# Expert gates applied to the experts' output rows instead of their hidden rows

**Profile.** The page is one execution under the profiler, slowest core; times in us unless marked ns, Lnnn a source line. Parts: engine busy times, 40 slices in busy tenths (PEclk is TensorE's granted clock), DMA queues, the critical chain, the costliest instruction groups (busy, mean ns, idle before and its releaser), DMA issues.

```text
span 827.0 us, 16161 instructions
## 1 busy us (share of the span) xinstructions
PE 740.6 (90%) x5740; PEld 581.7 (70%) x5740; DVE 642.0 (78%) x1346; ACT 440.3 (53%) x881; POOL 443.4 (54%) x379
## 2 busy tenths in 40 slices
PE   6965698869699989999989999898899999999997
PEld 4753354346468766788777888686678878888987
DVE  6857499788778899987999897989989795543342
ACT  4964487745544533564545556634447344554442
POOL 6000000000567666798678977766878786543343
PEclk9997799989899999999999999999999999999999
DMA  8859354846132111110111111110212211000000
GB/s 266 219 149 340 85 173 121 265 129 225 31 105 71 36 31 52 50 43 26 40 39 40 39 40 39 35 32 27 85 39 97 77 26 53 1 26 1 27 27 26
DMA packets 65722, 66.79 MB, mean 81 GB/s; under 512 B 13078, under 2 KB 54363, under 8 KB 65388
## 3 DMA queue, kind: packets, MB, share of 16 engines
q1 hardware_dynamic: 64972, 60.37, 24.7%
q10 hardware_dynamic: 672, 5.41, 1.8%
HBM read 51.41 MB, written 13.11 MB: 78 GB/s over the span
## 4 chain that ended last, share of the span: by engine, by line
PE 46%; DVE 17%; issue 10%; POOL 3%; ACT 1%; DVEq 0%; POOLq 0%; ACTq 0%
PE bank L1335 9%; PE bank L1128 7%; PE bank L1129 6%; PE bank L1130 6%; PE bank L1323 4%; DVE d_acc L1944 3%; PE bank L1269 3%; PE bank L1281 3%; DVE d_xc L1961 2%; DVE d_y L1981 2%; PE bank L1396 2%; DVE d_zs L1954 1%; PE bank L1397 1%; PE bank L1398 1%; POOL d_steps L1757 1%
## 5 line engine op out<-in xcount | busy, mean ns | idle before, releaser
L1944 DVE SCALAR_TENSOR_TENSOR d_acc<-bank,cw,d_acc 128x504 f32<-128x504 f32 (+2 forms) x192 | 140.8, 733 | 37.3 <-ACT d_acc L1546 32.2
L1716 POOL TENSOR_TENSOR d_steps<-d_da_s,tri 128x1024 fp32r<-128x1024 f32 x64 | 125.1, 1955 | 28.2 <-DVE d_da_s L1906 28.2
L1737 POOL TENSOR_TENSOR d_yg<-d_y,d_zs 128x512 f32<-128x512 f32 x64 | 84.2, 1316 | 83.7 <-DVE d_y L1981 83.6
L1335 PE MATMUL bank<-w_out,d_yg 128*128 128x256 f32 x512 | 128.1, 393 | 0.0
L1335 PEld LDWEIGHTS bank<-w_out,d_yg 128*128 128x128 f32 x512 | 92.4, 190 | 14.4
L1728 POOL TENSOR_TENSOR d_M<-d_decay,d_G 128x512 f32<-128x512 f32 x64 | 88.4, 1381 | 24.7 <-PE bank L1323 12.3
L1757 POOL TENSOR_TENSOR d_steps<-d_th,d_steps 128x256 fp32r<-128x256 f32 x72 | 53.0, 759 | 72.2 <-ACT d_steps L1641 70.2
L1546 ACT ACTIVATE d_acc<-bank,cb,cw 128x512 f32<-128x512 f32 x64 | 49.7, 777 | 77.4 <-PE bank L1130 77.4
L1703 POOL MEMSET d_gate<- 128x4 f32 x1 | 0.1, 111 | 166.3 <-POOLq L341 166.3
L1128 PE MATMUL bank<-XA,w_in 128*128 128x512 f32 x164 | 70.0, 427 | 11.0 <-DVE d_acc L1944 10.1
L1747 POOL TENSOR_TENSOR d_accq<-d_accq,d_ysq 128x512 f32<-128x512 f32 x60 | 79.2, 1321 | 0.1
(11 more groups left out here) (316 smaller groups left out, 1849.1 us busy)
## 6 DMA issues: line engine op xcount, KB each, us to landing
cr<-in_ctx_dram SPq DMA_DIRECT2D x32, 512.0 KB, 5.1
d_w_tile<-w_low SPq DMA_DIRECT2D x64, 256.0 KB, 2.6
w_raw<-in_L_attn_W_in_dram ACTq DMA_DIRECT2D x2, 2128.0 KB, 16.2
w_low<-a_ct SPq DMA_DIRECT2D x16, 256.0 KB, 4.4
w_in<-e_pair SPq DMA_DIRECT2D x16, 256.0 KB, 3.9
e_pair<-a_ct SPq DMA_DIRECT2D x9, 256.0 KB, 2.8
X<-in_x_dram SPq DMA_DIRECT2D x4, 512.0 KB, 7.8
distances<-a_ds SPq DMA_DIRECT2D x16, 128.0 KB, 3.4
```

What stands on the lines that cost most here:

```text
L1335: mm = pe.matmul((p_o0, p_o1)[t // 2][:, half(t)], lhsT=yg[:, i % 2, P * t:P * t + P], rhs=w_out[:, c, :], start=(c == 0 and t % 2 == 0), ...
L1716: pool.tensor_tensor(steps[:, i % 2], da_s[:, g % 2, :, 2 * c:2 * c + 2].rearrange("p q (h o) -> p q h o", o=1).broadcast_to([P, 2 * GT, 2 ...
L1737: pool.tensor_tensor(yg[:, i % 2], y1[:, i % 2], zs[:, i % RING], ALU.mult).then_inc(sm["yg_done"], 1)
L1944: ins = v.scalar_tensor_tensor(a, p_x[:, :].rearrange(AL, t=T)[:, :, 0:T - back], cw[:, i % CT, k:k + 1], a, ALU.mult, ALU.add)
```

**Timings so far.**

| what | value |
|---|---|
| time, median of 3 runs | 828.93 us (827.65 to 830.71) |
| profiled execution, its own time | 828.83 us |
| its span | 827.0 us |
| granted TensorE clock, mean | 0.965 |
| busy over the span: TensorE | 740.6 us (90%) |
| VectorE | 642.0 us (78%) |
| ScalarE | 440.3 us (53%) |
| GpSimd | 443.4 us (54%) |
| busy from 697.5 to 823.6 us (126.1 us): TensorE | 121.89 us |
| VectorE, ScalarE, GpSimd there | 50.66, 59.38, 52.85 us |

**Reference program.**

```python
x = x + xattn(ctx_1024, layernorm(x))       # time-warped alignment
x = x + mamba2(layernorm(x), ...)
x = x + ffn(layernorm(x), ...)

def ffn(x, ...):                            # E = 8 experts, D = 256, H = 128
    scores = sigmoid(x @ gate_W) * route_scale
    topk_scores, topk_idx = top_k(scores, 2)
    topk_w = topk_scores / topk_scores.sum(-1, keepdims=True)
    gate_full = einsum('bsk,bske->bse', topk_w, one_hot(topk_idx))
    h = gelu(einsum('bsd,edh->bseh', x, W1) + b1)
    y = einsum('bseh,ehd->bsed', h, W2) + b2
    expert_out = einsum('bse,bsed->bsd', gate_full, y)
    shared = gelu(x @ Ws1 + bs1) @ Ws2 + bs2
    return expert_out + shared
```

**Patch.** The hidden rows are no longer multiplied by gates, and the matmuls that spread the gates are gone, with the selector table, its making on GpSimd and its copy on ScalarE. Upper halves come from a second Gelu of the same bank for every expert. Every step's output is a sum of its own, in one of two bank pairs by turns. VectorE adds each to X, the shared expert's as it is, an expert's in a fused multiply-add with its gate as a scalar of the partition. The gates are kept in two buffers, and the transposes of the later groups use the two banks that held the spread gates.

```diff
                 def hidden(j):
...
-                    elif (j - 2) % EN == 0:
+                    else:
                         pe.wait_ge(sm["h_up"], j - 1)
-                    else:
-                        pe.wait_ge(sm["h_done"], (j - 2) // EN * E + (j - 2) % EN)
...
-                def spread_gate(j):
...
-                    pe.matmul((p_o0, p_o1)[k % 2][:, :], lhsT=sel[:, order[n], :], rhs=gT[:, g % 2, :], start=True,
-                              stop=True).then_inc(sm["gb_mm"], 1)
...
                 def down(j):
                     g, n = divmod(j, EN)
+                    if j >= 2:
+                        pe.wait_ge(sm["f_acc"], 2 * (j - 1))
+                    elif j:
+                        pe.wait_ge(sm["ssq_out"], NG)
+                    else:
                         pe.wait_ge(sm["xd_done"], LAST)
                         pe.wait_ge(sm["e_done"], LAST)
...
-                        o = sums[g % 2][t // 2][:, half(t)]
+                        o = sums[j % 2][t // 2][:, half(t)]
...
-                        pe.matmul(o, lhsT=x[0], rhs=w[:, 0], start=False, stop=False, skip_group_check=True)
+                        pe.matmul(o, lhsT=x[0], rhs=w[:, 0], start=(n > 0 and t % 2 == 0), stop=False, skip_group_check=True)
...
-                    ins = act.activation(th[:, j % 2], psum[:, :], ACT.Gelu, bias=b)
-                    if n == 0:
-                        up_free(j)
-                        act.activation(hh_up[:, j % 2], psum[:, :], ACT.Gelu, bias=b).then_inc(sm["h_up"], 1)
-                    else:
-                        ins.then_inc(sm["h_done"], 1)
+                    act.activation(th[:, j % 2], psum[:, :], ACT.Gelu, bias=b)
+                    if j >= 2:
+                        act.wait_ge(sm["f_mm"], 2 * (j - 1))
+                    else:
+                        act.wait_ge(sm["seg"], LAST)
+                    act.activation(hh_up[:, j % 2], psum[:, :], ACT.Gelu, bias=b).then_inc(sm["h_up"], 1)
...
-                def gated(j):
...
-                    v.tensor_tensor(th[:, j % 2], th[:, j % 2], (p_o0, p_o1)[k % 2][:, :], ALU.mult).then_inc(sm["hg_done"], 1)
-
-                def add_experts(g):
+                def add_expert(j):
+                    g, n = divmod(j, EN)
                     for b in range(2):
-                        v.wait_ge(sm["f_mm"], 2 * (g * EN + EN - 1) + b + 1)
+                        v.wait_ge(sm["f_mm"], 2 * j + b + 1)
+                        if n:
+                            v.wait_ge(sm["f_acc"], 2 * (j - 1) + b + 1)
                         for t in (2 * b, 2 * b + 1):
-                            ins = v.tensor_tensor(X[:, GT * g + t, :], X[:, GT * g + t, :], sums[g % 2][b][:, half(t)], ALU.add)
+                            own, part = X[:, GT * g + t, :], sums[j % 2][b][:, half(t)]
+                            if n:
+                                e = order[n]
+                                ins = v.scalar_tensor_tensor(own, part, gate[:, g % 2, t, e:e + 1], own, ALU.mult, ALU.add)
+                            else:
+                                ins = v.tensor_tensor(own, own, part, ALU.add)
                         ins.then_inc(sm["f_acc"], 1)
...
-                for j in range(1, STEPS):
+                for j in range(2, STEPS + 2):
                     g, n = divmod(j, EN)
-                    if n:
-                        gated(j)
                     if j == 4:
                         y_scale(slice(2 * GT, NT), 3)
                         update_x(2)
...
+                    add_expert(j - 2)
...
-                add_experts(NG - 1)
```

More of the change, by code:

```diff
@@ L118, in perceiver @@
         b_3 = sb("b_3", [P, D], F32R)
-        sel = sb("sel", [P, E, P], F32R)
         w_gate = sb("w_gate", [P, KC, E])
@@ L234, in perceiver @@
             later_f = tb("later_f", [P, P])
-            sel_f = tb("sel_f", [P, E, P])
             b_raw = tb("b_raw", [P, D])
@@ L392, in _ @@
                     ch.link(pool.tensor_scalar(row_id[:, :], row_id[:, :], STEP, None, ALU.mult))
[L393 to L396, removed]
                     ch.link(pool.memset(b_raw[:, :], 0.0))
@@ L810, in _ @@
                     act.activation(later[:, :], later_f[:, :], ACT.Copy).then_inc(w_ready, 1)
-                    act.activation(sel[:, :, :], sel_f[:, :, :], ACT.Copy)
                     act.wait_ge(s_w, 16 * N_W)
@@ L1000, in perceiver @@
         tot = buf("tot", [P, GT])
-        gate = buf("gate", [P, GT, E + 1])
+        gate = buf("gate", [P, 2, GT, E + 1])
         gate3 = buf("gate3", [P, GT, 3 * (E + 1)])
@@ L1040, in perceiver @@
                  "y_mm y_done yg_done sq_done accq_done o_mm o_taken ssq ssq_out r_sd logits sig gate_ready gate_t gt_ready h_mm "
-                 "h_done gb_mm hg_done h_up h_low f_mm f_acc d_chain out_done").split()
+                 "h_up h_low f_mm f_acc d_chain out_done").split()
         sm = {n: sem("d_" + n) for n in names}
@@ L1109, in _ @@
                     for b in range(2):
-                        sp.wait_ge(sm["f_acc"], 2 * g + b + 1)
+                        sp.wait_ge(sm["f_acc"], 2 * (g * EN + E) + b + 1)
                         finished(GT * g + 2 * b, 2)
@@ L1362, in biases, with down @@
                     pe.wait_ge(sm["gt_ready"], g + 1)
-                    if g >= 2:
-                        pe.wait_ge(sm["f_acc"], 2 * (g - 1))
-                    elif g == 0:
+                    for t in range(GT):
+                        pe.matmul(sums[g * EN % 2][t // 2][:, half(t)], lhsT=gT[:, g % 2, P * t:P * t + P], rhs=b_3[:, :],
+                                  start=(t % 2 == 0), stop=False, skip_group_check=True)
+                def down(j):
+                    g, n = divmod(j, EN)
[4 more added lines that the diff above has]
+                    else:
                         pe.wait_ge(sm["xd_done"], LAST)
                         pe.wait_ge(sm["e_done"], LAST)
-                    else:
[L1369 to L1372, removed]
-                def spread_gate(j):
[L1375 to L1382, removed]
-                    pe.matmul((p_o0, p_o1)[k % 2][:, :], lhsT=sel[:, order[n], :], rhs=gT[:, g % 2, :], start=True,
-                              stop=True).then_inc(sm["gb_mm"], 1)
-                def down(j):
-                    g, n = divmod(j, EN)
                     if n == 0:
@@ L1395, in down @@
                         x = [part[:, j % 2, P * t:P * t + P] for part in (hh_up, hh_low)]
-                        pe.matmul(o, lhsT=x[0], rhs=w[:, 0], start=False, stop=False, skip_group_check=True)
+                        pe.matmul(o, lhsT=x[0], rhs=w[:, 0], start=(n > 0 and t % 2 == 0), stop=False, skip_group_check=True)
                         pe.matmul(o, lhsT=x[0], rhs=w[:, 1], start=False, stop=False, skip_group_check=True)
-                        mm = pe.matmul(o, lhsT=x[1], rhs=w[:, 0], start=False, stop=(n == E), skip_group_check=True)
+                        mm = pe.matmul(o, lhsT=x[1], rhs=w[:, 0], start=False, stop=True, skip_group_check=True)
                         if t % 2:
@@ L1444, in _ @@
                 squares_sum(NG - 1, p_y0)
-                spread_gate(1)
-                spread_gate(2)
                 for j in range(3, STEPS + 2):
@@ L1450, in _ @@
                     down(j - 2)
-                    if j < STEPS and j % EN:
-                        spread_gate(j)
                     g, n = divmod(j, EN)
                     if j == 4:
-                        gate_transpose(1, p_y1)
+                        pe.wait_ge(sm["o_taken"], NG)
+                        gate_transpose(1, p_o1)
                     if g in (1, 2):
                         if n == 4:
-                            pe.wait_ge(sm["f_acc"], 2 * g)
                             for c in range(KC):
-                                ln_half("ln2", g + 1, c, sums[(g + 1) % 2][c])
+                                ln_half("ln2", g + 1, c, (p_o0, p_o1)[c])
                         if n == 5:
-                            gate_logits(g + 1, sums[(g + 1) % 2][0])
-                        if n == 8:
-                            gate_transpose(g + 1, sums[(g + 1) % 2][1])
+                            gate_logits(g + 1, p_o0)
+                    if g in (2, 3) and n == 0:
+                        gate_transpose(g, p_o1)
             @block.scalar
@@ L1536, in gate_take @@
                     if g >= 2:
-                        act.wait_ge(sm["gb_mm"], (g - 1) * E)
+                        act.wait_ge(sm["f_mm"], 2 * ((g - 2) * EN + 1))
                     if g == 0:
@@ L1623, in gelu @@
                     b, psum = b_1[:, order[n]:order[n] + 1], (p_x, p_z)[j % 2]
-                    ins = act.activation(th[:, j % 2], psum[:, :], ACT.Gelu, bias=b)
-                    if n == 0:
-                        up_free(j)
-                        act.activation(hh_up[:, j % 2], psum[:, :], ACT.Gelu, bias=b).then_inc(sm["h_up"], 1)
-                    else:
-                        ins.then_inc(sm["h_done"], 1)
```

(52 more changed lines are left out.)

**Predicted.** The prediction took TensorE to bound the expert stage, its instructions following without a gap. Its terms, -7.4 - 1.5 - 0.7 + 4 + 0.7 + 1 = -3.9 us, gave 825.0 us, range 820.5 to 830.0 us.

**After the run.** The kernel now needs 0.96% less time.

| what | before | after |
|---|---|---|
| time, median of 10 runs each | 829.59 us (827.65 to 830.71) | 822.14 us (818.03 to 824.78) |
| ratio after / before | | 0.9904, 95% interval 0.9882 to 0.9926 |
| profiled execution, its own time | 828.83 us | 818.56 us |
| its span | 827.0 us | 816.8 us |
| first output of the stage to the 34th (of 36), in the profiled execution | 121.76 us (696.06 to 817.82) | 113.98 us (694.30 to 808.28) |

The kernel became 7.5 us faster. The profiled execution after is near the fast end of its runs, and 1.76 us of its lead are there before the stage's first output (694.30 against 696.06 us). There the change takes out the making of the selector table alone, and over the profiled executions of all seven kernels here that first output came between 694.30 and 700.69 us, the old and the new ones mixed; so the stage is compared by the last row: 7.78 us less.

What follows compares the result with a forecast made beforehand.

Steps and rivals of the forecast that it cites:

- TensorE's time: Expert stage: 32 gate spreads of 0.23 us each leave TensorE's path, -7.4 us.
- The entry, 1.5 us: Stage entry: TensorE's waits of 0.5 us for spread banks and 0.6 us for a lower half go, about -1.5 us.
- Waits of 4 us for a bank pair in the first group: First group: 7.6 us of X updates and statistics precede sums of experts 2 to 4; TensorE waits some 4 us.
- the term of +4 us: First group: TensorE's expected wait for a bank pair behind VectorE's X updates and statistics, +4 us in the sum.
- Later groups under 1 us: Later groups: gate computation spreads thinly enough for waits under 1 us together, +0.7 us in the sum.
- The end, 0.7 us won and 1 us lost: Stage end: last lower half needs no gated copy, -0.7 us; two experts' sums behind the last matmuls, +1 us.
- The strongest way to the other side: All groups: multiply-adds cost 0.66 us, VectorE lags, TensorE waits some 8 us more, 833 us; chance of slower 0.13.

**Why the prediction was right in direction and cause, and half the size.**

The forecast was 825.0 us (3.9 us less) with a range of 820.5 to 830.0 us; the measured 822.14 us lies in it, 7.5 us less than before. In this part "output j" is the group of 12 matmuls that step j of the expert stage's 36 steps adds, counted from 0, and the interval to output j runs from the start of output j - 1 to that of output j; a steady interval was 3.06 us before and is 2.83 us after.

**The main cause: TensorE's time.** The forecast said that TensorE bounds the expert stage and that 32 gate spreads of 0.23 us, 7.4 us, leave its path. Shown: with 30 of the 32 spreads left out of the kernel before, and VectorE's product kept but no longer waiting for a spread, it took 820.54 us against 829.14 us, ratio 0.9907 (interval 0.9880 to 0.9933), as much as the whole change gains (0.9904). In its trace the stretch from output 0 to 33 shortened by 6.55 us, where the spreads left out there are 6.7 us; and in the last group, where TensorE waits for nothing, the intervals shortened by 0.23 us each, there and in the new kernel alike. The rest of the change is about even. By the intervals of the new kernel, beyond the spreads, 1.4 us are gained at the entry, 0.3 us in the first group and 0.4 us at the end, and 1.1 us are lost in the two groups between; with the spreads that is 8.4 us from output 0 to the end of the profiled executions (130.9 and 122.5 us), where the medians have 7.5 us.

**The entry, 1.5 us: right.** The forecast was that two waits at the stage's entry go, since no bank has to be freed for a spread and no gated product stands ahead of the lower half. From output 0 to 1 it took 7.31 us before and 5.44 us after; without the two spreads that were there (0.46 us) this is 1.4 us.

**Waits of 4 us for a bank pair in the first group: the step that failed.** The place and the mechanism were right: VectorE's updates of X for groups 2 and 3 and its statistics stand in order ahead of the sums of experts, and TensorE waits for a bank pair. Two things were off. The size: TensorE idled 2.2 us there (0.32 and 1.89 us ahead of outputs 5 and 6), and with that VectorE work cut to 8 of 256 columns the new kernel came from output 1 to 8 in 20.22 us rather than 22.95 us, 2.7 us less. Its time, 817.60 us in 4 runs (ratio 0.9877, interval 0.9843 to 0.9912, against 0.9904), is too coarse to settle this. And the forecast counted the work as a new cost only, as if TensorE's instructions had followed each other without a gap everywhere in the kernel before. That kernel paid for the same work: its gated product (VectorE's multiplication of the hidden rows by the gates) stood behind the statistics, ScalarE's copy waited 2.80 us for it, two table loads and the next Gelu followed, and the interval to output 8 was 5.06 us, with 1.11 and 0.61 us of TensorE waiting. With that VectorE work cut, the kernel before came from output 1 to 8 in 21.85 us rather than 24.62 us, 2.8 us less (ratio of its time 0.9979, interval 0.9958 to 1.0000). The change takes the product and the copy out, so the interval to output 8 is 2.83 us after. Net, the term of +4 us is about zero: +2.7 us of new delay, -2.8 us of old. That is the bulk of what the forecast missed; the other misses are under 1 us each and of either sign.

**Later groups under 1 us: slightly too small.** TensorE waited 0.6 us for the layernorm rows and 1.0 us for the gates of the next group, 1.6 us in two groups. From output 8 to 26 the new kernel gained 2.6 us where the sixteen spreads are 3.7 us, so the net loss was 1.1 us.

**The end, 0.7 us won and 1 us lost: the gain was right, the loss too large.** From the start of output 33 to the end it is 9.2 us before and 8.5 us after; beyond the spread, 0.4 us are gained. TensorE's wait for the last lower half fell from 0.82 to 0.25 us. VectorE ended 0.79 us behind the last matmul before and 0.98 us after, so its sums cost 0.2 us there and not 1 us: at 0.41 us for a multiply-add it was abreast.

**The strongest way to the other side** was that a multiply-add costs the 0.66 us of the X update. It took 0.41 us (52.9 us of busy time for 128). The 0.66 us was the mean length of instructions that overlap, while the 0.44 us beside it was busy time divided by the count; counted that way the eight updates of 4.8 us are 0.60 us each, and in the new kernel, with GpSimd idle, four took 1.68 us, 0.42 us each.

**Costs are not additive.** One matmul of 512 columns per expert step put back into the new kernel, without any wait, made the steady step 3.06 us again, but cost 4.2 us of the expected 6.9 us from output 0 to 33 (ratio 0.9960 against 0.9904). With VectorE's first-group work cut as well, it cost 5.6 us, once the 3.1 us of two falls of TensorE's clock are taken off that the execution with the cut alone did not have; the other 1.3 us lie in the four intervals in which TensorE had waited for layernorm rows and gates from VectorE. In the new kernel TensorE's time is worth its full length only in those steps where it waits for nothing.

What stays open: the stretch before the stage differs by 1.76 us in the two profiled executions. Over seven such executions, of both kernels and their variants, it lasted 694.3 to 700.7 us, old and new mixed; no run isolated what the selector table, which is no longer made there, cost. Nor did a run separate, where the spreads were left out, TensorE's time from the product's wait for the spread; the last group's steps, where TensorE waits for nothing, are what shows the 0.23 us clean.

**What to carry to other kernels.**

Where one engine bounds a stage without a gap, each instruction taken from it pays its issue interval (0.23 us here), in the steps where that engine waits for nothing, and moving the work to an engine with room is worth it even if that engine gets more work in all (VectorE's busy time in 34 outputs rose from 49.3 to 76.8 us). When you price a new wait on in-order work, look for what the same work already delays in the old kernel: follow its old readers to the next interval that is longer than a steady step. And price an in-order engine by the burst that stands ahead of its due work, not by its mean.

**What the runs showed of the hardware.**

**The clock fell without a pause of TensorE.** Ahead of output 13 the new kernel runs 24 matmuls of 8 columns for the gates of the next group, without a gap: TensorE was busy for all of 736 to 739 us, and its last pause, of 0.32 us, ended at 733.54. Then the granted clock fell to its lower level, 1.2 GHz (0.50 from 740 to 742 us), and matmuls of 512 columns came every 0.43 us rather than every 0.23 us. With VectorE's first-group work cut, the same 24 matmuls were followed by no fall in the profiled execution. Busy time by stretch (PE, PEld, DVE, ACT, POOL, granted clock, DMA share, GB/s), first the new kernel:

```profile
739.00:742.00 3.00, 3.00 (x14) 2.64 (x14) 0.00 (x0) 1.97 (x3) 0.67 (x1) 0.60 0.00 0
```

then with the cut:

```profile
739.00:742.00 3.00, 3.00 (x21) 2.74 (x22) 0.00 (x0) 2.39 (x4) 0.52 (x1) 1.00 0.00 0
```

The interval to output 13 was 7.00 us with the fall and 5.50 us without: a fall costs 1.5 us. Such a group of matmuls passes twice in the stage. In the seven profiled executions 11 of the 14 passages had a fall, each during these matmuls or under 1 us behind them; in the kernel before the profile lists no pause of TensorE in the 6 us ahead of them. Why three had none, no run shows. The executions before and after had two falls each, those with the cut one (kernel before) and none (new kernel), so stretches of single executions are only comparable with the same number of falls.

**The X update was slower beside GpSimd.** Four updates, each with two operands in SBUF, took 1.68 us at 703.95, when GpSimd was idle, and 2.97 us at 707.24, when GpSimd subtracted halves until 707.77 and again from 708.23 on for 1.70 us, itself slower than its usual 1.43 us. Four multiply-adds, with one operand in a bank, took 1.66 us at 705.66, though GpSimd was busy from 706.34 on, and GpSimd took its usual 1.43 us there; eight took 3.19 us at 715.25, though GpSimd was busy until 715.88. GpSimd's timeline in the new kernel:

```profile
706.34 1.43 POOL L1716 TENSOR_TENSOR d_steps<-d_th,d_steps 128x256 fp32r<-128x256 f32 x2 [2.76 <-ACT d_steps L1604]
708.23 1.70 POOL L1716 TENSOR_TENSOR d_steps<-d_th,d_steps 128x256 fp32r<-128x256 f32 x2 [0.46 <-ACT d_steps L1604]
...
714.46 1.42 POOL L1716 TENSOR_TENSOR d_steps<-d_th,d_steps 128x256 fp32r<-128x256 f32 x2 [1.98 <-ACT d_steps L1604]
```

The Trainium skill ("SBUF — State Buffer", section "SBUF: two separate sides") says that a VectorE instruction with two SBUF inputs and a GpSimd instruction that reads SBUF exclude each other at a shared port pair for the whole instruction. These rows agree in that the updates, with two SBUF inputs, and the subtraction slowed each other while the multiply-adds did not. Full exclusion they do not show: 1.68 us alone, 0.53 us of the first subtraction and 1.43 us of the second are 3.64 us, and the stretch lasted 2.97 us.

**A switch of ScalarE's tables cost the load alone.** In the kernel before, the root at 723.38 began 0.01 us behind the end of a load of 1.28 us that followed the copy before it by 0.02 us. The Trainium skill ("ScalarE: Activation LUTs", section "What ACT_TABLE_LOAD costs") gives about 1283 ns for the load, as measured here, and about 1380 ns of draining besides, which these rows do not show.
